# Six instead of four tables picked by one-hot products, 104 instead of 112 gathers, and a last block taken sample by sample

## The chip, the cores and the metric

One Trainium2 chip, one of its cores. The metric is the device time of one execution in microseconds, the median of the runs. All times below are microseconds unless marked ns.

## The reference

512 samples carry 32 ids each. For each sample 32 rows of 256 floats are looked up, the dots of all 496 pairs of rows are taken, 16 dense values are appended, and a small network gives one number.

```python
e = jnp.stack([tbl_0[ids[:, 0]], ..., tbl_31[ids[:, 31]]], axis=1)      # (512, 32, 256)
dots = jnp.einsum('bnd,bmd->bnm', e, e)
z = dots[:, iu, ju]                                  # i < j: 496 values
h = jnp.concatenate([z, dense_ctx], axis=1)          # (512, 512)
h = jnp.maximum(h @ W_top1 + b_top1, 0.0)            # (512, 512)
h = jnp.maximum(h @ W_top2 + b_top2, 0.0)            # (512, 256)
y = h @ W_top3                                       # (512, 1)
```

Everything is float32. The tables have 1000, 1250 or 12500 rows.

## The kernel before

**Two ways to look a row up.** Four fields with tables of 1000 rows (`PICKED`) are "picked": the whole table is loaded in 8 chunks of 128 rows, and for each chunk TensorE multiplies it by a one-hot matrix (chunk rows x 512 samples), which gives the rows of all samples already transposed, summed over chunks in PSUM. To stay exact the table is split into `high` (a float32r cast by ScalarE, L439) and `low` (the table minus `high`, by VectorE, L503, from a copy that ScalarE stages in PSUM, L444), with a product for each (`pick`, L265). VectorE makes the one-hot matrices (`one_hot`, L494). A "part" is 4 chunks: one load of 512 KB by SyncE (`load_part`, L195) in 3 slots, `high` and `low` in 2 slots. ScalarE copies the sums out (`copy_picked`, L450 and L451): the first 256 samples into `xt`, the rest into `later`; VectorE does so for the last field's second half (L576, L577).

The other 28 fields are gathered: each of GpSimd's 112 gathers (L235) fetches 128 rows, 4 fields of the 32 samples of a "block", into one of 32 slots of `x`. 7 gathers make a block, 16 blocks the batch. A gather beyond the 32nd waits until TensorE has turned the one 32 before it.

**From rows to dots.** TensorE transposes (`turn`, L249) two gathers a step (`STEPS`) into one of two PSUM banks; ScalarE copies each into `xt` (`copy_turned`, L429), a ring of 8 blocks; `turn` waits for the copy of the step two before it. For blocks 8 to 11 and 12 to 15 ScalarE must first bring the picked fields from `later` into the ring: `copy_later` (L462), two copies of 512 elements a partition. `dots(b)` (L289) multiplies pairs of samples of a block with themselves, 64 x 64, which also gives products across samples that are not wanted; `keep_pairs` (L514, VectorE) copies the wanted half of the wanted squares into `pairs` under a mask. `lay_out(t)` (L308) moves the pairs of a tile with small products by pieces of an identity so that they lie along partitions; `add_dense` (L529) adds the dense values; layers 1 to 3 follow (L320, L354) with `relu1`, `relu2` and `store_y` on VectorE. Tiles hold 4, 4, 4, 2 and 2 blocks. fp32 products are two instructions each in the profile, transposes one.

**The order on TensorE** is written out by hand: all parts of picking, with two turning steps ahead of the last two parts; then for each block b a turn, `dots(b - 1)`, more turns up to block b's gathers, and in between, tile by tile, `lay_out` (4 blocks after the tile's first), `layer1`, `layer2` and `layer3` one, two and three blocks later (L362 to L397). The last block's branch (L398 on) ends with layers of tile 3 among the last turns, `dots(15)`, `lay_out`, and the layers of the last tile. Each engine takes its instructions in order. ScalarE's copies of turned steps and `copy_later` stand in one queue: `copy_later(t)` comes after the copy whose number follows that of the step with the second gather of the quarter's last block (L482).

**SyncE's order**: row numbers, ids of the first picked field, `row_of`, parts 0 and 1, other ids, mask, the other parts as slots come free, then dense values and weights (in the slots of the parts), at the end `y`. **VectorE's start**: the row numbers' base is added (L556), `pairs` is zeroed (L562, two memsets of 2048 elements), then the one-hots.

Of the kernel before, what the change touches and what calls it, by code (L numbers as in the profile page):

```python
# [13 lines left out]
P = 128  # L14
# [6 lines left out]
PICKED = (1, 2, 4, 5)  # L21
# [4 lines left out]
PART_CHUNKS = 4  # L26
PARTS = CHUNKS // PART_CHUNKS
PART_SLOTS = 3
SPLIT_SLOTS = 2
HOT_SLOTS = 4  # L30

# [4 lines left out]
BLOCK_GATHERS = len(FETCHED) // QUAD  # L36
GATHERS = BLOCKS * BLOCK_GATHERS
X_SLOTS = 32

STEPS = tuple((g, g + 2) for g in range(0, GATHERS - 2, 2)) + ((GATHERS - 2, GATHERS - 1), (GATHERS - 1, GATHERS))  # L40
STEP_OF = {g: i for i, step in enumerate(STEPS) for g in range(*step)}

# [12 lines left out]
EARLY_STEPS = 2  # L55
# [8 lines left out]
def build(nc, tables, rows, picked, picks, row_of, kept, w1, dense, b1, w2, b2, w3, y):  # L64
# [6 lines left out]
    with ExitStack() as ctx:  # L71
# [9 lines left out]
        rows_in = sb("rows_in", [P, BLOCK_GATHERS + GATHERS], I32)  # L81
# [5 lines left out]
        later = sb("later", [P, HALVES, N_PICKED, SAMPLES - RING_SAMPLES])  # L87
# [7 lines left out]
        w1_sb = loads[:, 0:2, :].rearrange("p l w -> p (l w)").rearrange("p (c n) -> p c n", c=COLS)  # L95
        w2_sb = loads[:, 2, :].rearrange("p (c n) -> p c n", c=n1)

        kept_sb = sb("kept_sb", [P, DUO * FIELDS], I32)
# [19 lines left out]
        staged_wide = part_wide // 2  # L118

        rows_loaded = sem("rows_loaded")  # L120
# [9 lines left out]
        pairs_zeroed = sem("pairs_zeroed")  # L130
# [58 lines left out]
        def _(sp):  # L189
            def load_part(i):  # L190
                if i >= PART_SLOTS:

                    sp.wait_ge(staged, (i - PART_SLOTS + 1) * 2)
# [9 lines left out]
            sp.dma_start(rows_in[:, :], rows).then_inc(rows_loaded, 16)  # L203
# [3 lines left out]
            for i in range(1, n_parts):  # L207
                load_part(i)
                if i == 1:
# [3 lines left out]
            sp.wait_ge(staged, n_parts * 2)  # L213
# [11 lines left out]
        def _(pool):  # L225
# [5 lines left out]
            for g in range(GATHERS):  # L231
                if g >= X_SLOTS:

                    pool.wait_ge(turned, STEP_OF[g - X_SLOTS] + 1)
                nc.gpsimd.indirect_dma_start(  # L235
                    x[:, g % X_SLOTS, :], None, tables,
                    bass.IndirectOffsetOnAxis(rows_sb[:, g:g + 1], 0)).then_inc(gathered[g % X_SLOTS], 16)

        @block.tensor
        def _(pe):  # L240
# [12 lines left out]
            def pick(part):  # L253
                t, half = divmod(part, PARTS)
                pe.wait_ge(low_ready, (part + 1) * 2)
                if half == 0 and t >= 2:

                    pe.wait_ge(picked_ready, HALVES * (t - 1))
                for at in range(PART_CHUNKS):
                    i = part * PART_CHUNKS + at  # L260
                    pe.wait_ge(hot_ready, i + 1)
                    for h in range(HALVES):
                        for split in (high, low):
# [6 lines left out]
                    last_one.then_inc(hot_used, 1)  # L270

            def dots(b):
                pe.wait_ge(xt_ready, STEP_OF[(b + 1) * BLOCK_GATHERS - 1] + 1)
                if b == 0:
                    pe.wait_ge(picked_ready, N_PICKED * HALVES - 1)
                    pe.wait_ge(last_picked_ready, 1)
                if b >= RING and b % TILE_BLOCKS[0] == 0:
                    pe.wait_ge(later_ready, (b - RING) // TILE_BLOCKS[0] + 1)
                if b >= 2:

                    pe.wait_ge(pairs_ready, b - 1)

                wide = DUO * FIELDS
                for g in range(BLOCK_GROUPS):
                    for h in range(HALVES):
                        for u in range(GROUP // DUO):
                            first = b % RING * BLOCK + g * GROUP + u * DUO
                            ins = xt[:, h, first:first + DUO, :].rearrange("p s f -> p (s f)")
                            last_one = nc.tensor.matmul(  # L289
                                dots_ps[b % 2][u * wide:(u + 1) * wide, g * wide:(g + 1) * wide],  # L290
                                ins, ins, start=(h == 0), stop=(h == HALVES - 1))
                last_one.then_inc(dots_done, 1)

            def lay_out(t):


                pe.wait_ge(pairs_ready, FIRST_BLOCK[t + 1])
# [5 lines left out]
                for s in range(GROUP):  # L303
                    for upper in (True, False):
                        begin = s * FIELDS + (UPPER if upper else 0)
                        for q in range(QUARTERS):
                            first = s % DUO * FIELDS + q * COLS + (UPPER if upper else 0)
# [54 lines left out]
            for part in range(n_parts):  # L362
                pick(part)
                if part == n_parts - 2:
                    for _ in range(EARLY_STEPS):
                        turn(next(turning))

            def turn_next(b):

                for i in turning:  # L370
                    turn(i)
                    return i + 1 < len(STEPS) and STEPS[i + 1][1] <= (b + 1) * BLOCK_GATHERS

            for b in range(BLOCKS - 1):
# [4 lines left out]
                for t in range(TILES):  # L379
# [8 lines left out]
                    if b == FIRST_BLOCK[t + 1] + 1:  # L388
                        for n in range(n1):
                            if n == n1 // 2:  # L390
                                more = more and turn_next(b)
                            layer1(t, n)
                while more:
# [5 lines left out]
            layer3(last - 2)  # L399
            for n in range(n1):  # L400
                if n == n1 // 2:
                    turn_next(b)
                layer1(last - 1, n)
            turn_next(b)
            for n in range(n2):
                layer2(last - 1, n, all_chunks)
            turn_next(b)
            layer3(last - 1)
            dots(BLOCKS - 1)
            lay_out(last)  # L410
# [8 lines left out]
        def _(act):  # L419
            def copy_turned(i):  # L420
                act.wait_ge(turned, i + 1)
                for at, g in enumerate(range(*STEPS[i])):
                    b, o = divmod(g, BLOCK_GATHERS)
                    if b >= RING and (o == 0 or at == 0):

                        act.wait_ge(dots_done, b - RING + 1)
                    begin = b % RING * BLOCK
                    source = turned_ps[i % 2][:, at * HALVES * P:(at + 1) * HALVES * P]
                    last_one = nc.scalar.copy(  # L429
                        xt[:, :, begin:begin + BLOCK, o * QUAD:(o + 1) * QUAD],  # L430
                        source.rearrange("p (h s f) -> p h s f", h=HALVES, f=QUAD))
                last_one.then_inc(xt_ready, 1)

            def split_high(part):
# [5 lines left out]
                for i in range(2):  # L440
                    if part > 0:

                        act.wait_ge(low_ready, (part - 1) * 2 + i + 1)
                    nc.scalar.copy(staged_ps[i][:, :], loads[:, part % PART_SLOTS, i * staged_wide:(i + 1) * staged_wide]  # L444
                                   ).then_inc(staged, 1)

            def copy_picked(t, h):
                act.wait_ge(hot_used, (t + 1) * CHUNKS)
                sums = picked_ps[t % 2][h]
                nc.scalar.copy(xt[:, h, :, len(FETCHED) + t], sums[:, 0:RING_SAMPLES])  # L450
                nc.scalar.copy(later[:, h, t, :], sums[:, RING_SAMPLES:]).then_inc(picked_ready, 1)  # L451

            def copy_later(t):

                act.wait_ge(picked_ready, N_PICKED * HALVES - 1)
                act.wait_ge(last_picked_ready, 1)
                begin = (FIRST_BLOCK[t] - RING) * BLOCK
                wide = TILE_BLOCKS[0] * BLOCK

                act.wait_ge(dots_done, FIRST_BLOCK[t] - RING + TILE_BLOCKS[0])  # L460
                for h in range(HALVES):
                    last_one = nc.scalar.copy(xt[:, h, begin:begin + wide, len(FETCHED):],  # L462
                                              later[:, h, :, begin:begin + wide].rearrange("p t s -> p s t"))
                last_one.then_inc(later_ready, 1)

            for part in range(SPLIT_SLOTS):
                split_high(part)
            for part in range(n_parts):
                if part + SPLIT_SLOTS < n_parts:
                    split_high(part + SPLIT_SLOTS)  # L470
                if part == n_parts - 2:
                    for i in range(EARLY_STEPS):
                        copy_turned(i)
                if part % PARTS == PARTS - 1:
                    copy_picked(part // PARTS, 0)
                    if part < n_parts - 1:
                        copy_picked(part // PARTS, 1)
            for i in range(EARLY_STEPS, len(STEPS)):
                copy_turned(i)
                for t in range(RING // TILE_BLOCKS[0], SAMPLES // TILE):  # L480

                    if i == STEP_OF[(t * TILE_BLOCKS[0] - 1) * BLOCK_GATHERS + 1] + 1:  # L482
                        copy_later(t)

        @block.vector
        def _(dve):
# [10 lines left out]
            def split_low(part):  # L497

                dve.wait_ge(high_ready, part + 1)
                for i in range(2):  # L500
                    dve.wait_ge(staged, part * 2 + i + 1)
                    wide = slice(i * staged_wide, (i + 1) * staged_wide)
                    nc.vector.tensor_tensor(low[part % SPLIT_SLOTS][:, wide], staged_ps[i][:, :],  # L503
# [172 lines left out]
```

## Time and profile before

| | |
|---|---|
| median of 3 runs | 163.52 us (162.88 to 164.75) |
| profiled execution, its own time | 164.86 us |
| its span, first to last instruction | 163.0 us |
| TensorE busy, mean granted clock | 132.3 us (81%), 0.979 of full |
| GpSimd busy | 109.7 us (67%) |
| ScalarE busy | 61.9 us (38%) |
| VectorE busy | 53.4 us (33%) |

In the rows, PE is TensorE's products, DVE VectorE, ACT ScalarE, POOL GpSimd and SP SyncE; L265 is line 265 of the kernel. A slice is a fortieth of the span, 4.08 us, and a digit its busy share in tenths. The chain of waits is followed back from the last instruction: to what released it, or to the instruction before it on its engine. Idle time of an engine that is not on the chain costs nothing.

### The profile page before, as it was taken

The page shows a single profiled execution, that of the slowest core. Times are in us where ns is not written, and L with a number is a line of the kernel's source. Part 1 is how long each engine was busy: PE and PEld are TensorE (multiplying, and loading weights), DVE is VectorE, ACT ScalarE, POOL GpSimd, SP SyncE. Part 2 cuts the span into 40 slices and gives each one's busy share as a digit, 9 for nine tenths or more (in the row PEclk, how much of TensorE's full clock was granted, in tenths as well). Part 3 has the DMA queues.
Part 4 walks back from the last instruction along what each step waited for, and adds up shares of the span by engine and source line. Part 5 has one row for each costly group of instructions (what it writes and reads, how often), then busy time and mean ns, then how long its engine had stood idle before and what let it go on. Part 6 is the DMA issues. An engine that isn't in the chain of part 4 may idle for free.

```text
span 163.0 us, 4691 instructions
## 1 busy us (share of the span) xinstructions
PE 132.3 (81%) x2052; PEld 112.4 (69%) x2052; DVE 53.4 (33%) x109; ACT 61.9 (38%) x155; POOL 109.7 (67%) x118
## 2 busy tenths in 40 slices
PE   0049999999978789799895979989595988699964
PEld 0037777778767678798774869878484977487863
DVE  2946788786202111213220111232020121212243
ACT  3180595958235451232437123242713332203100
POOL 4877777777777777777777777777777777760000
PEclk9999999999999999999999699999999999969999
DMA  3898577446994333343333334333433333331000
GB/s 62 283 392 315 138 251 240 146 118 212 386 343 120 116 107 97 110 117 104 101 108 119 100 101 112 114 101 101 113 115 99 101 112 114 101 103 32 4 4 1
DMA packets 8134, 22.43 MB, mean 138 GB/s; under 512 B 2865, under 2 KB 2993, under 8 KB 7858
## 3 DMA queue, kind: packets, MB, share of 16 engines
q0 software_dynamic: 5376, 14.69, 29.9%
q1 hardware_dynamic: 2738, 7.45, 13.6%
q8 instruction: 16, 0.26, 0.6%
q14 instruction: 4, 0.03, 0.0%
HBM read 22.12 MB, written 0.00 MB: 136 GB/s over the span
## 4 chain that ended last, share of the span: by engine, by line
PE 65%; ACT 9%; DMA 8%; POOL 7%; issue 5%; DVE 2%; SPq 1%; POOLq 1%; DVEq 0%
PE dots_ps L289 19%; PE turned_ps L249 11%; PE dots_ps L265 11%; PE h_ps L320 9%; PE laid_ps L265 9%; POOL x L235 7%; ACT xt L429 7%; DMA x<-tables,rows_sb 5%; DMA loads<-picked 3%; PE laid_ps L308 3%; PE h_ps L354 1%; ACT xt L462 1%; DVE pairs L514 1%; DVE low L503 1%; POOLq L71 1%
## 5 line engine op out<-in xcount | busy, mean ns | idle before, releaser
L235 POOL DMA_INDIRECT x<-tables,rows_sb x112 | 109.0, 973 | 35.5 <-issue 28.9
L429 ACT COPY xt<-turned_ps 128x256 f32<-128x256 f32 x112 | 35.1, 382 | 71.1 <-PE turned_ps L249 71.1
L289 PE MATMUL dots_ps<-xt 128*64 128x64 f32 x1024 | 35.1, 230 | 10.6 <-ACT xt L429 10.6
L289 PEld LDWEIGHTS dots_ps<-xt 128*64 128x64 f32 x1024 | 32.8, 143 | 14.2 <-ACT xt L429 13.9
L249 PE MATMUL turned_ps<-ident,x 128*128 128x128 f32 x224 | 35.2, 287 | 5.3 <-DMA x<-tables,rows_sb 4.0
L249 PEld LDWEIGHTS turned_ps<-ident,x 128*128 128x128 f32 x224 | 24.8, 143 | 10.8 <-DMA x<-tables,rows_sb 4.6
L514 DVE COPY_PREDICATED pairs<-kept_sb,dots_ps 128x512 f32<-128x512 int32 x16 | 11.6, 727 | 57.2 <-PE dots_ps L289 52.0
L265 PE MATMUL dots_ps<-hot,high 128*128 128x512 f32 x32 | 13.9, 436 | 10.4 <-DVE low L503 10.4
L494 DVE TENSOR_SCALAR hot<-picks_sb,row_of_sb 128x512 fp32r<-128x512 int16 x32 | 15.7, 517 | 7.6 <-PE dots_ps L265 5.6
L265 PEld LDWEIGHTS dots_ps<-hot,high 128*128 128x128 f32 x32 | 6.6, 208 | 12.9 <-issue 10.4
L320 PE MATMUL h_ps<-z,loads 128*128 128x128 f32 (+1 forms) x176 | 14.7, 252 | 0.6 <-issue 0.6
L320 PEld LDWEIGHTS h_ps<-z,loads 128*128 128x128 f32 (+1 forms) x176 | 13.8, 167 | 1.1 <-issue 1.1
L439 ACT CAST high<-loads 128x1024 fp32r<-128x1024 f32 x8 | 8.4, 1050 | 16.0 <-PE dots_ps L265 8.5
L265 PE MATMUL dots_ps<-hot,low 128*128 128x512 f32 x32 | 13.3, 417 | 0.0
L265 PE MATMUL laid_ps<-hot,high 128*128 128x512 f32 x32 | 12.9, 403 | 0.0
L265 PE MATMUL laid_ps<-hot,low 128*128 128x512 f32 x32 | 12.5, 391 | 0.0
L503 DVE TENSOR_TENSOR low<-h_ps,high 128x512 fp32r<-128x512 f32 x16 | 10.3, 683 | 0.4 <-ACT h_ps L444 0.4
L538 DVE TENSOR_SCALAR h<-h_ps,b_sb 128x128 f32<-128x128 f32 (+1 forms) x17 | 4.5, 325 | 15.2 <-PE h_ps L320 15.2
L308 PE MATMUL laid_ps<-pairs,ident 128*32 128x128 f32 (+1 forms) x320 | 8.2, 255 | 1.3 <-DVE pairs L514 1.3
L444 ACT COPY h_ps<-loads 128x512 f32<-128x512 f32 x16 | 8.8, 583 | 0.0
L308 PEld LDWEIGHTS laid_ps<-pairs,ident 128*32 128x32 f32 x320 | 7.1, 111 | 2.4 <-DVE pairs L514 2.2
L320 PE MATMUL h_ps<-h,loads 128*128 128x128 f32 (+1 forms) x96 | 8.5, 252 | 0.2 <-DVE h L538 0.2
(37 smaller groups left out, 62.1 us busy)
## 6 DMA issues: line engine op xcount, KB each, us to landing
loads<-picked SPq DMA_DIRECT2D x8, 512.0 KB, 4.5
x<-tables,rows_sb POOLq DMA_INDIRECT x112, 2.8
dense_sb<-dense SPq DMA_DIRECT2D x1, 1024.0 KB, 5.4
loads<-w SPq DMA_DIRECT2D x1, 1024.0 KB
loads<-w SPq DMA_DIRECT2D x1, 512.0 KB
picks_sb<-picks SPq DMA_DIRECT2D x1, 384.0 KB, 7.2
picks_sb<-picks SPq DMA_DIRECT2D x1, 128.0 KB, 3.1
rows_in<-rows SPq DMA_DIRECT2D x1, 59.5 KB, 1.8
```

What stands on the lines that cost most here:

```text
L235: nc.gpsimd.indirect_dma_start(x[:, g % X_SLOTS, :], None, tables, bass.IndirectOffsetOnAxis(rows_sb[:, g:g + 1], 0)).then_inc(gathered[g ...
L249: last_one = nc.tensor.transpose(turned_ps[i % 2][:, to:to + P], x[:, g % X_SLOTS, h * P:(h + 1) * P], ident[:, UPPER:])
L265: last_one = nc.tensor.matmul(picked_ps[t % 2][h][:, :], split[part % SPLIT_SLOTS][:, begin:begin + P], hot[i % HOT_SLOTS][:, :], start=(i ...
L289: last_one = nc.tensor.matmul(dots_ps[b % 2][u * wide:(u + 1) * wide, g * wide:(g + 1) * wide], ins, ins, start=(h == 0), stop=(h == HALVE ...
L308: last_one = nc.tensor.matmul(laid_ps[t % 2][q * FIELDS:(q + 1) * FIELDS, s * wide:(s + 1) * wide], ident[:, begin:begin + FIELDS], pairs[ ...
L320: last_one = nc.tensor.matmul(out[part], weights[:, part], ins, start=start, stop=stop)
L429: last_one = nc.scalar.copy(xt[:, :, begin:begin + BLOCK, o * QUAD:(o + 1) * QUAD], source.rearrange("p (h s f) -> p h s f", h=HALVES, f=Q ...
L439: nc.scalar.copy(high[part % SPLIT_SLOTS][:, :], loads[:, part % PART_SLOTS, :]).then_inc(high_ready, 1)
L444: nc.scalar.copy(staged_ps[i][:, :], loads[:, part % PART_SLOTS, i * staged_wide:(i + 1) * staged_wide]).then_inc(staged, 1)
L494: nc.vector.tensor_scalar(hot[i % HOT_SLOTS][:, :], picks_sb[:, t, :], row_of_sb[:, c:c + 1], None, ALU.is_equal).then_inc(hot_ready, 1)
L503: nc.vector.tensor_tensor(low[part % SPLIT_SLOTS][:, wide], staged_ps[i][:, :], high[part % SPLIT_SLOTS][:, wide], ALU.subtract).then_inc( ...
L514: nc.vector.copy_predicated(pairs[t % 2][:, :, begin:begin + BLOCK_GROUPS], mask, dots_ps[b % 2][:, :].rearrange("p (g f) -> p f g", f=DUO ...
```

## The change

- **Picking.** Six fields (1, 2, 4, 5, 6, 8) are picked. A part is 2 chunks (256 KB), 6 load slots, 4 slots of `high` and `low`. `pick` issues all `high` products of a part before it waits for `low`. ScalarE stages a part with one copy of 512 elements. All sums go to `later`, which now holds all 512 samples; `copy_later` brings each quarter of 128 samples into `xt`: the first right after picking (fields 0 to 4 ahead of its end), quarters 1 to 3 with two copies of 768 elements each.
- **Gathers.** 26 fields remain: 24 in groups of four (6 gathers a block) and 2 "singles", gathered for 128 samples at once, first in each quarter: 104 gathers in all. The row numbers come in two transfers, the first for 12 gathers, each with its base beside it.
- **Turns.** Six steps are turned among the parts of picking. The last block's six gathers hold whole samples in order, a step each.
- **Last block.** The dots of blocks 14 and 15 are taken sample by sample (32 x 32, four samples side by side, 128 instructions a block); block 15's in six pieces among layer 1 and 2 of tile 3, as its gathers come. The last piece goes to another bank with a mask step of its own.
- **Start.** `pairs` is zeroed by a transfer instead of VectorE; the first part is loaded before the ids.

```diff
-PICKED = (1, 2, 4, 5)
+PICKED = (1, 2, 4, 5, 6, 8)
-PART_CHUNKS = 4
-PART_SLOTS = 3
-SPLIT_SLOTS = 2
+PART_CHUNKS = 2
+PART_SLOTS = 6
+SPLIT_SLOTS = 4
+BLOCK_QUADS = len(FETCHED) // QUAD
+GROUPED = BLOCK_QUADS * QUAD
+SINGLES = len(FETCHED) - GROUPED
+QUARTER_BLOCKS = P // BLOCK
+QUARTER_GATHERS = SINGLES + QUARTER_BLOCKS * BLOCK_QUADS
+GATHERS = SAMPLES // P * QUARTER_GATHERS
+FIRST_GATHERS = 12
+LAST_FROM = GATHERS - BLOCK_QUADS
+STEPS = tuple((g, min(g + 2, LAST_FROM)) for g in range(0, LAST_FROM, 2)) + tuple(
+    (g, g + 1) for g in range(LAST_FROM, GATHERS))
+LAST_SPLIT = (BLOCK_QUADS - 1) * P // GROUPED // (P // FIELDS)
-EARLY_STEPS = 2
+EARLY_PARTS = (12, 14, 16, 18, 20, 22)
...
+            first = 2 * FIRST_GATHERS
+            sp.dma_start(rows_in[:, 0:first], rows[:, 0:first]).then_inc(rows_loaded[0], 16)
+            load_part(0)
             load_picks(0, 1)
             sp.dma_start(row_of_sb[:, :], row_of).then_inc(row_of_loaded, 16)
-            load_part(0)
+            load_part(1)
+            load_part(2)
+            sp.dma_start(rows_in[:, first:], rows[:, first:]).then_inc(rows_loaded[1], 16)
...
             def pick(part):
...
-                pe.wait_ge(low_ready, (part + 1) * 2)
+                pe.wait_ge(high_ready, part + 1)
+                for split in (high, low):
+                    if split is low:
+                        pe.wait_ge(low_ready, part + 1)
+                    for at in range(PART_CHUNKS):
+                        i = part * PART_CHUNKS + at
+                        if split is high:
+                            pe.wait_ge(hot_ready, i + 1)
+                        for h in range(HALVES):
...
+            def group_dots(b, g, bank):
+                for h in range(HALVES):
+                    for s in range(GROUP):
+                        ins = xt[:, h, b % RING * BLOCK + g * GROUP + s, :]
+                        last_one = nc.tensor.matmul(
+                            bank[s * FIELDS:(s + 1) * FIELDS, g * FIELDS:(g + 1) * FIELDS],
+                            ins, ins, start=(h == 0), stop=(h == HALVES - 1))
+                return last_one
...
             b = BLOCKS - 1
+            layer3(last - 2)
             turn_next(b)
             dots(b - 1)
+            layer1(last - 1, 0)
             turn_next(b)
+            last_dots(0, 1)
+            layer1(last - 1, 1)
             turn_next(b)
+            last_dots(1, 2)
+            layer1(last - 1, 2)
+            turn_next(b)
+            last_dots(2, 4)
+            layer1(last - 1, 3)
+            turn_next(b)
+            last_dots(4, 5)
+            layer2(last - 1, 0, all_chunks)
+            turn_next(b)
+            last_dots(5, LAST_SPLIT)
+            layer2(last - 1, 1, all_chunks)
+            last_dots(LAST_SPLIT, BLOCK_GROUPS)
+            lay_out(last)
             layer3(last - 1)
...
+            def copy_later(quarter, first, end):
+                if quarter * QUARTER_BLOCKS >= RING:
+                    act.wait_ge(dots_done, (quarter + 1) * QUARTER_BLOCKS - RING)
+                to = quarter * P % RING_SAMPLES
                 for h in range(HALVES):
+                    last_one = nc.scalar.copy(
+                        xt[:, h, to:to + P, len(FETCHED) + first:len(FETCHED) + end],
+                        later[:, h, first:end, quarter * P:(quarter + 1) * P].rearrange("p t s -> p s t"))
...
+            for i in range(copied, len(STEPS)):
                 copy_turned(i)
+                for quarter in range(1, SAMPLES // P):
+                    if i == STEP_OF[first_gather(quarter * QUARTER_BLOCKS - 1) + 1] + 1:
+                        copy_later(quarter, 0, N_PICKED).then_inc(later_ready, 1)
```

## Rows read from the trace of the kernel before

**Rows 1.** The page's 40 slices: TensorE's busy tenths and its granted clock.

```profile
PE   0049999999978789799895979989595988699964
PEclk9999999999999999999999699999999999969999
```

**Rows 2.** Groups by line and shape: count, busy us, mean ns; idle before, releasers.

```profile
L235 POOL DMA_INDIRECT x<-tables,rows_sb x112 | 109.0, 973 | 35.5 <-issue 28.9 <-PE turned_ps L249 4.9 <-DVE rows_sb L556 1.7
...
L494 DVE TENSOR_SCALAR hot<-picks_sb,row_of_sb 128x512 fp32r<-128x512 int16 x32 | 15.7, 517 | 7.6 <-PE dots_ps L265 5.6 <-PE laid_ps L265 2.0
...
L503 DVE TENSOR_TENSOR low<-h_ps,high 128x512 fp32r<-128x512 f32 x16 | 10.3, 683 | 0.4 <-ACT h_ps L444 0.4
...
L462 ACT COPY xt<-later 128x512 f32<-128x512 f32 x4 | 4.1, 1093 | 0.0
```

**Rows 3.** GpSimd's timeline, first and last gather: start us, length us.

```profile
3.16 1.10 POOL L235 DMA_INDIRECT x<-tables,rows_sb  x1 [1.67 <-DVE rows_sb L556]
...
145.00 0.94 POOL L235 DMA_INDIRECT x<-tables,rows_sb  x1 [0.30 <-issue]
```

**Rows 4.** The chain in order of time, to 48 us: start, us, what.

```profile
1.20 0.42 SPq L199
...
2.13 5.24 DMA loads<-picked
...
10.43 9.37 PE dots_ps L265 x32
...
27.56 7.78 PE dots_ps L265 x32
...
39.23 0.87 PE turned_ps L249 x8
...
43.80 0.68 ACT xt L450
...
45.85 2.08 PE dots_ps L289 x64
```

**Rows 5.** The chain from 63 to 84 us.

```profile
63.17 1.96 PE laid_ps L308 x64
...
69.08 0.59 PE turned_ps L249 x4
...
71.46 0.44 PE turned_ps L249 x4
71.90 1.79 PE h_ps L320 x16
...
74.16 0.66 ACT xt L429 x2
...
78.86 0.89 PE h_ps L320 x8
...
83.60 0.53 PE h_ps L354 x4
```

**Rows 6.** The waits (us in total, times, longest) and the chain at 137 us.

```profile
PE turned_ps L249 <- DMA x<-tables,rows_sb: 4.0, 5, 1.0
...
137.49 3.85 DMA x<-tables,rows_sb
```

**Rows 7.** Timeline of ScalarE and the chain, around the copy from later.

```profile
85.28 2.07 ACT L462 COPY xt<-later 128x512 f32<-128x512 f32 x2
...
87.95 2.95 PE L289 MATMUL dots_ps<-xt 128*64 128x64 f32 x64 [1.84 <-ACT xt L429]
...
90.90 1.05 PE turned_ps L249 x4
```

**Rows 8.** The chain from 148 us to the last layers.

```profile
148.94 1.10 PE h_ps L320 x32
...
154.95 0.72 DVE pairs L514
...
155.72 1.10 PE laid_ps L308 x64
...
157.41 0.69 PE h_ps L320 x16
```

More of the change, by code:

```diff
@@ L253, in pick @@
             def pick(part):
-                t, half = divmod(part, PARTS)
-                pe.wait_ge(low_ready, (part + 1) * 2)
-                if half == 0 and t >= 2:
+                t = part // PARTS
+                if part % PARTS == 0 and t >= 2:
                     pe.wait_ge(picked_ready, HALVES * (t - 1))
[L259 to L263, printed above, removed]
+                pe.wait_ge(high_ready, part + 1)
[7 more added lines that the diff above has]
+                        for h in range(HALVES):
                             begin = at * DIM + h * P
@@ new lines, in last_dots @@
+            def last_dots(first, end):
+                b = BLOCKS - 1
+                pe.wait_ge(xt_ready, STEP_OF[LAST_FROM + (end * GROUP * GROUPED - 1) // P] + 1)
+                if first == 0:
+                    pe.wait_ge(pairs_ready, b - 1)
+                if end == BLOCK_GROUPS:
+                    pe.wait_ge(pairs_ready, b)
+                for g in range(first, end):
+                    last_one = group_dots(b, g, dots_ps[(b + 1) % 2 if end == BLOCK_GROUPS else b % 2])
+                if end >= LAST_SPLIT:
+                    last_one.then_inc(dots_done, 1)
@@ L363, in _ @@
                 pick(part)
-                if part == n_parts - 2:
-                    for _ in range(EARLY_STEPS):
-                        turn(next(turning))
+                if part in EARLY_PARTS:
+                    turn(next(turning))
             def turn_next(b):
@@ L378, in _ @@
                     more = more and turn_next(b)
-                for t in range(TILES):
+                for t in range(last - 1):
                     if b == FIRST_BLOCK[t + 1]:
@@ L392, in _ @@
                             layer1(t, n)
+                if b == BLOCKS - 2:
+                    lay_out(last - 1)
                 while more:
@@ L439, in split_high @@
                 nc.scalar.copy(high[part % SPLIT_SLOTS][:, :], loads[:, part % PART_SLOTS, :]).then_inc(high_ready, 1)
[L440 to L445, printed above, removed]
+                if part >= 2:
+                    act.wait_ge(low_ready, part - 1)
@@ L447, in copy_picked @@
+                nc.scalar.copy(staged_ps[part % 2][:, :], loads[:, part % PART_SLOTS, :]).then_inc(staged, 1)
             def copy_picked(t, h):
                 act.wait_ge(hot_used, (t + 1) * CHUNKS)
[L449 to L460, printed above, removed]
+                nc.scalar.copy(later[:, h, t, :], picked_ps[t % 2][h][:, :]).then_inc(picked_ready, 1)
@@ L461, in copy_later @@
+            def copy_later(quarter, first, end):
+                act.wait_ge(picked_ready, HALVES * end if end < N_PICKED else HALVES * N_PICKED - 1)
+                if end == N_PICKED:
+                    act.wait_ge(last_picked_ready, 1)
+                if quarter * QUARTER_BLOCKS >= RING:
+                    act.wait_ge(dots_done, (quarter + 1) * QUARTER_BLOCKS - RING)
+                to = quarter * P % RING_SAMPLES
                 for h in range(HALVES):
-                    last_one = nc.scalar.copy(xt[:, h, begin:begin + wide, len(FETCHED):],
-                                              later[:, h, :, begin:begin + wide].rearrange("p t s -> p s t"))
@@ L584, in _ @@
                     keep_pairs(b - 1)
-                for t in range(TILES):
+                for t in range(last):
                     if b == FIRST_BLOCK[t + 1]:
@@ L614, with by_gather @@
     fetched = [tables[f] for f in FETCHED]
-    base = np.cumsum([0] + [t.shape[0] for t in fetched[:-1]]).astype(np.int32)
-    base = np.tile(base.reshape(BLOCK_GATHERS, QUAD).T, (BLOCK, 1))
-    rows = ids[:, list(FETCHED)].reshape(BLOCKS, BLOCK, BLOCK_GATHERS, QUAD)
-    rows = rows.transpose(1, 3, 0, 2).reshape(P, GATHERS)
+    bases = np.cumsum([0] + [t.shape[0] for t in fetched[:-1]]).astype(np.int32)
+    def by_gather(values):
+        columns = []
+        for quarter in range(SAMPLES // P):
+            part = values[quarter * P:(quarter + 1) * P]
+            columns.append(part[:, GROUPED:])
+            grouped = part[:, :GROUPED].reshape(QUARTER_BLOCKS, BLOCK, BLOCK_QUADS, QUAD)
+            columns.append(grouped.transpose(1, 3, 0, 2).reshape(P, QUARTER_BLOCKS * BLOCK_QUADS))
+        columns = np.concatenate(columns, axis=1)
+        columns[:, LAST_FROM:] = values[-BLOCK:, :GROUPED].reshape(BLOCK_QUADS, P).T
+        return columns
+    given = by_gather(ids[:, list(FETCHED)])
+    base = by_gather(np.tile(bases, (SAMPLES, 1)))
     picked = np.zeros((N_PICKED, P * CHUNKS, DIM), tables[0].dtype)
```

213 lines of the change are left out of this document (121 added, 92 removed).

## The prediction

> **What bounds the kernel now.** I first read the page's 40 slices. TensorE is at 7 to 9 tenths from the fourth slice to the last but two, and its granted clock falls in two slices only [rows 1]: this engine is near its bound, and a gain elsewhere counts only where TensorE waits for it. The groups of instructions name the second engine: 112 gathers of 0.97 us each on GpSimd, 109.0 us busy [rows 2]. Its timeline has the first start at 3.16 and the last at 145.00, a mean of 1.28 us from start to start; the last ones stand 0.95 + 0.30 = 1.25 us apart [rows 3]. I then followed the chain in order of time. It has three stages. Picking is a TensorE stage: 10.43 to 43.80, 32 products per 7.78 us [rows 4]. From the first dots at 45.85 to about 112 the chain still runs over TensorE (dots, turns, layers), since picking left it behind the gathers [rows 4, 5]. After that TensorE has caught up and the chain goes through gathers, with the five waits for their transfers (4.0 us) all there, and a landing 3.85 us after the gather's start [rows 3, 6]. The last gather therefore lands near 148.9, and TensorE reaches its turn later, behind queued layer work. The last view is the timeline around 85 us: one ScalarE copy pair from `later` takes 2.07 us, dots behind it wait 1.84 us, and they then take 2.95 us for the usual 2.09, with the next turns at 1.05 for 0.60; that is the slice whose granted clock is 0.6, a mean of the 2.4 and 1.2 GHz levels [rows 1, 5, 7]. Such a wait thus costs its length and about 1.4 us more (0.87 for the dots, 0.45 for the turns, 0.1 for the laying out).
>
> **Gathers.** Each quarter of 128 samples takes 2 + 4 x 6 = 26 of them, 104 in all for 112. If the first starts at 3.0, and 2 us of the present disturbances (141.8 - 111 x 1.25 = 3.1) stay, the last starts at 3.0 + 103 x 1.25 + 2 = 133.8 and lands at 137.6, 11 us earlier than now. Moving the zeroing of `pairs` to a transfer, and splitting the row numbers, at most take the 3.1 us away; no wait is left for them to shorten if TensorE is later than that, as comes out below.
>
> **Picking.** 6 fields x 8 chunks x 2 halves x 2 splits make 192 products for 128, at 0.243 us [rows 4]. The start: the first part now lands 5.24 us after its issue at 2.13. It is half the size and is issued second, at 1.20; between half of 5.24 and all of it after that gives 3.8 to 6.4. I take 5.0, nearer the whole as part of the time is no transfer, and 0.7 for the smaller cast and its hand-off: first product at 5.7. The subtraction (0.68 us, [rows 2]) and the staged copy of the same 512 elements ahead of it go beside the four high products (0.97 us at full clock, more before it rises), so no more than some 0.4 us of them shows, once. Then 192/32 x 7.78 = 46.7, the slow first 3 us as now (9.37 - 7.78 = 1.6), and six early turns at 0.87/2 = 2.6: picking ends at 56.6, 12.8 later than now. VectorE needs 2 x 0.52 + 0.68 = 1.7 us for a part in which TensorE needs 1.94 [rows 2, 4], so it keeps up; if every part's hand-off showed 0.2 us, 24 parts would add 4.8. The low bound is 0, as 0.243 is TensorE's own spacing. Loads have six slots of 1.94 us ahead of them against 5.24 for a larger one.
>
> **To the first dots.** ScalarE has to lay 5 fields of the first 128 samples into `xt`: 2 x 640 elements, at 1.093 us for 512 [rows 2], so 2 x 1.37 = 2.7. It begins after the copy of the last early turn, 56.6 - 1.94 + 0.7 = 55.4, and with the copy of the sixth field (0.4) ends at 58.5. First dots at 58.6, for 45.85 [rows 4]. The weights are asked for when the last part is staged, near 50; at present they and the mask hold no TensorE work, and the first mask may come as late as the third dots at 68.
>
> **The blocks.** The twelve gathers turned early and the even count (6) of gathers per block take the small waits for ScalarE away: dots then need a step with another turn behind it (now a copy of 0.66 us stands alone before most dots, [rows 5]). What a tile of four blocks has on TensorE: dots 4 x 2.09, 13 turns at 0.44 to 0.60 (7.0 in all, [rows 5]), laying out 1.96, layer 1 2 x 1.79, layer 2 2 x 0.89, layer 3 0.53; 23.2 in all. And a new stall: the copy from `later` is now made for quarters 1, 2 and 3, each 2 x 768 elements instead of 2 x 512, so 2.07 x 1.5 = 3.1 us. It stands in ScalarE's queue after step 11, 24 or 37, and dots 3, 7 and 11 need step 12, 25 or 38, which is behind it. TensorE has one more turn to do, then stands for about 2.8 us (now 1.84 for 2.07), and pays the clock's 1.4 us after it. Now there are two such copies, and the second falls into the time when gathers are awaited anyway. With 0.5 for the remaining small waits a tile takes 23.2 + 2.8 + 1.4 + 0.5 = 27.9. From dots 0 to dots 4, without the layers and with 10 turns: 8.4 + 5.8 + 2.0 + 2.9 + 1.4 + 0.6 = 21.1. So dots 4 start at 79.7, dots 8 at 107.6, dots 12 at 135.5 (now 67.0 for dots 4).
>
> Do gathers ever hold this up? Dots 12 need gathers landed by about 118. Does TensorE hold the gathers up? Gather 44 wants to start at 60, and its buffer is free when step 6 is turned, at 57.2; later ones have more room. So TensorE is the bound from end to end, and GpSimd stands idle at the end.
>
> **The last blocks.** From dots 12: dots 12 and 13 4.2; turns 44 to 49 2.8; layers 1 and 2 of tile 2 5.4; layer 3 0.5; laying out 1.1; dots 14 in the new form; layer 1 of tile 3 2 x 1.10 [rows 8] and layer 2, of half the size, 1.3; five single turns 1.25; dots 15. The new form has 64 products of 32 columns on four column groups, 128 instructions, for 64. No row shows it. The laying out of a short tile has 64 instructions on four column groups with 64 columns in 1.10 us, 17 ns each; this is nearest and gives 2.2 us; as slow as the present dots' 32.6 ns it is 4.2, and with time by columns alone half of 2.2. I take 2.2. Sum 23.2: last dots end at 158.7. This uses turns done between the layers, so ScalarE's two or three small copies for a gather lie beside about 1.1 us of products.
>
> *A rule against this:* the Trainium skill, "TensorE: Matmul & The Clock Gate", section "Wait — 56ns, not 53.3ns?", puts a floor of about 25 ns under the start-to-start distance of small matmuls. The 17 ns just named is below it, so the trace disagrees for four column groups. By the Trainium skill's floor each of the two new dots would take 128 x 25 ns = 3.2 us.
>
> **The end.** Mask for two groups only and its hand-offs 0.35 (now 0.72 + 0.06), laying out 1.10, dense addition up to layer 1 0.6, and from there as now, 157.41 to 163.0, 5.6 [rows 8]. Span 158.7 + 7.65 = 166.4. Against 163.0 that is +3.4. The profiled execution took 164.86 with 1.86 around its span, and would become 168.2; the median of the runs shown is 163.52, 1.34 below it, and becomes **166.9 us**. In short: picking +12.8, 16 fewer transposes -2.4, a shorter last step -2, one stall more and longer ones +3.5; the remainder, -8.5, is in waits for gathers and for single copies that go.
>
> **Rivals.**
> *The clock stays up* over the three stalls. For: between picking and dots 0 TensorE now stands 1.2 us (2.05 less two turns, [rows 4]) without a slow stretch after it. Against: 1.84 us dropped it [rows 7]. Worth 3 x 1.4 = 4.2: 162.7.
> *The quarter copies are cheap*, at a cost by instruction and not by element: 0.7 us each, so stalls of 1.2 us that cost no clock; 3 x (1.6 + 1.4) = 9.0 less: 157.9. It decides on the other side as soon as a pair takes under 1.8 us. Against: 512 elements from `later` take 1.09 us where 512 elements of VectorE's plain comparison take 0.52, so elements do count [rows 2].
> *Picking is fed too slowly*, by 0.2 us for each part, or the first part lands later: +4.8, with gather 44 then 2 us late but still hidden: 171.7.
> *Small products do not get faster with fewer columns*: between 17 ns and the present dots' 32.6 ns, in the middle at 25, adds 2 x 1.0 for both blocks: 168.9. The Trainium skill's floor (the page and section named above) would give the same.
> That the gathers still decide is excluded unless TensorE saves over 10 us.
>
> **Chances.** Forecast 0.50 (alone 164.5 to 169), clock up 0.17, cheap copies 0.13, slow feed 0.12, slow small products 0.08. Below 161.9 and above 165.1 a difference of 1% can be told from none. Faster: the cheap copies and a little of the clock case, 0.17; within 1%: the rest of it and the forecast's low edge, 0.23; slower 0.60. Range 160.8 to 170.5.
>
> **What would show it.** First product at 5.7, picking's end at 56.6, dots 0 at 58.6; last gather at about 134 with over 15 us until its turn; three TensorE waits of 2.8 us at dots 3, 7 and 11, each with slow dots after it; dots 12 at 135.5; 2.2 us for the new dots. A TensorE that waits for gathers after 120, or no slow dots, would make the prediction wrong.

## The result and the profile after

The changed kernel takes 166.22 us, the median of four runs (165.38 to 167.12); the kernel before took 163.20 beside it. The ratio is 1.016 (95% interval 1.010 to 1.022): slower, by 1.0 to 2.2%. Some executions of a kernel fall in a slower state of the chip; ratios and their intervals, here and below, leave those out, and medians hold them. The profiled execution has a span of 165.3 us, 2.3 more than before.

The page's slices first, TensorE, its granted clock and GpSimd:

```profile
PE   0598999999999879489999939999967999997984
...
POOL 4777777777777777777777777777777750000000
PEclk9999999999999999969999996999997899999999
```

GpSimd ends seven slices before the span does, and TensorE is busy to the end. The last gather's row:

```profile
134.18 0.95 POOL L267 DMA_INDIRECT x<-tables,rows_sb  x1 [0.30 <-issue]
```

Before, the granted clock fell in two places [rows 1]; now it falls in three, at 70, 98 and 125 us. The chain of waits of the changed kernel, the part up to the first dots (start, us, what):

```profile
5.45 9.79 DMA picks_sb<-picks
...
15.27 0.50 DVE hot L605
...
15.90 7.55 PE laid_ps L300 x32
23.46 7.25 PE dots_ps L300 x32
...
53.47 0.65 ACT xt L521 x2
54.12 2.46 ACT xt L565 x2
56.58 0.28 ACT xt L587
...
56.95 2.08 PE dots_ps L328 x64
```

This answers to [rows 4]. 32 products take 7.25 us for 7.78. TensorE's timeline has the last product of picking at 54.19, 1.08 us long: picking ends at 55.3, 11.5 us later than at 43.80, and the first dots start at 56.95 for 45.85, 11.1 us later. The ids of the other fields land 9.79 us after their issue and hold the one-hots up, which TensorE feels as 0.53 us.

The timelines of ScalarE and of TensorE around the three quarter copies (start, length, what; in brackets the idle time before and who ended it):

```profile
67.35 2.92 ACT L565 COPY xt<-later 128x768 f32<-128x768 f32 x2
...
94.42 2.93 ACT L565 COPY xt<-later 128x768 f32<-128x768 f32 x2
...
121.46 2.92 ACT L565 COPY xt<-later 128x768 f32<-128x768 f32 x2
```

```profile
70.88 3.30 PE L328 MATMUL dots_ps<-xt 128*64 128x64 f32 x64 [2.70 <-ACT xt L521]
74.10 0.97 PE L281 MATMUL turned_ps<-ident,x 128*128 128x128 f32 x4
...
97.96 3.10 PE L328 MATMUL dots_ps<-xt 128*64 128x64 f32 x64 [2.55 <-ACT xt L521]
100.99 1.12 PE L281 MATMUL turned_ps<-ident,x 128*128 128x128 f32 x4
...
124.98 2.87 PE L328 MATMUL dots_ps<-xt 128*64 128x64 f32 x64 [2.54 <-ACT xt L521]
127.78 1.12 PE L281 MATMUL turned_ps<-ident,x 128*128 128x128 f32 x4
```

This is the pattern of [rows 7], three times: TensorE waits for the copies of a turn that stand behind a quarter copy, 7.8 us in all, and the dots after it take 2.87 to 3.30 us instead of 2.02 to 2.09. The three dots are 3.1 us longer together and the turns after them 1.2.

The tail, from the chain of the changed kernel:

```profile
146.71 1.23 PE dots_ps L337 x82
147.94 0.61 PE h_ps L382 x14
148.55 1.16 issue
149.71 0.27 PE h_ps L382 x2
...
156.45 0.44 PE dots_ps L337 x32
...
156.92 0.31 DVE pairs L629
...
157.27 1.27 PE laid_ps L370 x64
...
162.04 0.40 issue
```

The mask between last dots and laying out is 0.31 for 0.72 us [rows 8], as the change means it. The new dots of block 14 take 1.23 us (the timeline counts 128 instructions in them), and in the middle of a layer TensorE stands for 1.16 us without any wait that the profile shows. The same happens in block 1's dots, after 43 of their 64 instructions, for 0.94 us, and in the last tile's layers for 0.40 us.

The groups of the waits and of the later copies:

```profile
L565 ACT COPY xt<-later 128x768 f32<-128x768 f32 x6 | 8.8, 1515 | 0.0
```

```profile
PE dots_ps L328 <- ACT xt L521: 8.1, 4, 2.7
```

No wait of TensorE for a gather is left, against the 4.0 us of [rows 6].

### The profile page after: what moved, and what is told of

Its sections match the earlier page's. It is cut to its first block, busy times and chain, and to the rows that moved or that the text cites. A ratio compares the mean times of both kernels' runs of the same rounds, so it can differ in the third digit from the quotient of the medians.

```text
span 165.3 us, 5158 instructions
## 1 busy us (share of the span) xinstructions
PE 143.6 (87%) x2228; PEld 123.9 (75%) x2228; DVE 61.4 (37%) x133; ACT 78.1 (47%) x181; POOL 101.5 (61%) x110
## 4 chain that ended last, share of the span: by engine, by line
PE 76%; ACT 9%; DMA 6%; issue 4%; SPq 3%; DVE 1%; ACTq 0%
PE dots_ps L328 19%; PE turned_ps L281 14%; PE h_ps L382 13%; PE laid_ps L300 12%; PE dots_ps L300 9%; DMA picks_sb<-picks 6%; ACT xt L565 6%; PE laid_ps L370 5%; ACT xt L521 3%; PE dots_ps L337 2%; SPq L217 2%; PE dots_ps L382 1%; PE turned_ps L382 1%; PE h_ps L416 0%; DVE hot L605 0%
## 5 line engine op out<-in xcount | busy, mean ns | idle before, releaser
L267 POOL DMA_INDIRECT x<-tables,rows_sb x104 | 100.8, 969 | 32.8 <-issue 28.6
L521 ACT COPY xt<-turned_ps 128x256 f32<-128x256 f32 x90 | 28.7, 379 | 54.3 <-PE turned_ps L281 54.3
L629 DVE COPY_PREDICATED pairs<-kept_sb,dots_ps 128x512 f32<-128x512 int32 (+3 forms) x17 | 11.3, 668 | 49.0 <-PE dots_ps L328 41.6
L605 DVE TENSOR_SCALAR hot<-picks_sb,row_of_sb 128x512 fp32r<-128x512 int16 x48 | 23.0, 506 | 10.2 <-PE laid_ps L300 2.8
L545 ACT CAST high<-loads 128x512 fp32r<-128x512 f32 x24 | 15.0, 623 | 12.2 <-DMA loads<-picked 11.9
L612 DVE TENSOR_TENSOR low<-h_ps,high 128x512 fp32r<-128x512 f32 x24 | 16.3, 679 | 0.6 <-ACT h_ps L549 0.6
L549 ACT COPY h_ps<-loads 128x512 f32<-128x512 f32 x24 | 14.1, 588 | 2.1 <-DVE low L612 2.1
L565 ACT COPY xt<-later 128x768 f32<-128x768 f32 (+1 forms) x8 | 11.4, 1472 | 0.0
L300 PEld LDWEIGHTS dots_ps<-hot,low 128*128 128x128 f32 x48 | 9.6, 200 | 2.2
L300 PEld LDWEIGHTS laid_ps<-hot,low 128*128 128x128 f32 x48 | 8.9, 188 | 2.1 <-DVE low L612 0.2
```

The source lines that it names most:

```text
L267: nc.gpsimd.indirect_dma_start(x[:, g % X_SLOTS, :], None, tables, bass.IndirectOffsetOnAxis(rows_sb[:, g:g + 1], 0)).then_inc(gathered[g ...
L300: last_one = nc.tensor.matmul(picked_ps[t % 2][h][:, :], split[part % SPLIT_SLOTS][:, begin:begin + P], hot[i % HOT_SLOTS][:, :], start=(i ...
L521: return nc.scalar.copy(xt[:, :, begin:begin + BLOCK, o * QUAD:(o + 1) * QUAD], source.rearrange("p (h s f) -> p h s f", h=HALVES, f=QUAD))
L545: nc.scalar.copy(high[part % SPLIT_SLOTS][:, :], loads[:, part % PART_SLOTS, :]).then_inc(high_ready, 1)
L549: nc.scalar.copy(staged_ps[part % 2][:, :], loads[:, part % PART_SLOTS, :]).then_inc(staged, 1)
L565: last_one = nc.scalar.copy(xt[:, h, to:to + P, len(FETCHED) + first:len(FETCHED) + end], later[:, h, first:end, quarter * P:(quarter + 1) ...
```

## The experiments

**Quarter copies in ScalarE's gaps.** TensorE's blocks all have a turn and then dots of 2.1 us, during which ScalarE has only that turn to copy. The edit puts each single copy there:

```diff
+LATER_AT = {8: (1, 0), 10: (1, 1), 20: (2, 0), 23: (2, 1), 33: (3, 0), 36: (3, 1)}
...
-                for quarter in range(1, SAMPLES // P):
-                    if i == STEP_OF[first_gather(quarter * QUARTER_BLOCKS - 1) + 1] + 1:
-                        copy_later(quarter, 0, N_PICKED).then_inc(later_ready, 1)
+                if i in LATER_AT:
+                    quarter, h = LATER_AT[i]
+                    last_one = copy_later(quarter, 0, N_PICKED, (h,))
+                    if h == HALVES - 1:
+                        last_one.then_inc(later_ready, 1)
```

> The changed kernel, with each quarter's two copies from `later` put singly after steps 8 and 10, 20 and 23, 33 and 36, where ScalarE is idle while TensorE does dots. Theory (the three quarter copies hold TensorE 7.8 us in all and cost another 4.6 us of low clock): all three stalls go, the granted clock stays at its upper level from 10 us on, the span is 165.3 - 12.4 = 152.9, which is 0.935 of the kernel before. Rival (TensorE soon meets the gathers, the last of which lands near 138): the second half of the gain turns into waits for gathers, span 158 to 160. Rival (a copy of 1.5 us does not fit beside dots of 2.1 us and the next turn's copy is late): each of six places costs 0.5 us, span 156.

Measured: 156.14 us, ratio 0.951 (0.945 to 0.957) to the kernel before, span 154.4. The clock row of its page:

```profile
PEclk9999999999999999999999999999999999999999
```

The three stalls and all slow stretches are gone (mean granted clock 1.0 for 0.969), and the span falls by 10.9 of the expected 12.4. The first rival fails, as TensorE has no wait for gathers; of the second rival's 3 us, 0.6 show (dots wait for copies 0.9 us in all, for 0.3 beside the three stalls). The rest of what is missing is spread too: TensorE waits 0.94 us for the ids (0.53), 1.1 for masks ahead of laying out (0.4), and two of the waits without a releaser take 2.8 together (2.1).

**One of the two copies moved.** As above, with

```diff
+LATER_AT = {8: (1, 0), 11: (1, 1), 20: (2, 0), 24: (2, 1), 33: (3, 0), 37: (3, 1)}
```

> As the kernel with copies in the gaps, but the second copy of each quarter stands where the change had it, so that dots 3, 7 and 11 wait for one copy of 1.46 us instead of two. This asks what a short wait of TensorE costs. Theory: three waits of about 1.15 us; if a wait that short leaves the clock up, the span is 152.9 + 3.5 = 156.4 with no slow dots; if it drops the clock as the waits of 2.6 us do, 3 x 1.5 more, 161. The row of the kernel before that has 1.84 us and then slow dots, and its 1.2 us ahead of dots 0 without, leave both open; I expect 156.4.

Measured: 158.70 us, ratio 0.968 (0.961 to 0.975), span 157.2, 2.8 above the kernel with both moved. A row of its TensorE timeline:

```profile
69.09 2.09 PE L329 MATMUL dots_ps<-xt 128*64 128x64 f32 x64 [1.31 <-ACT xt L522]
```

The dots after a wait of 1.31 us have their usual length, so the clock stays up; its mean is 1.0. But the length of the last wait alone does not decide. Here are one row of the kernel with two slots (below) and one of the kernel before:

```profile
105.38 2.09 PE L328 MATMUL dots_ps<-xt 128*64 128x64 f32 x64 [2.54 <-ACT xt L521]
```

```profile
142.56 2.94 PE L289 MATMUL dots_ps<-xt 128*64 128x64 f32 x64 [0.74 <-ACT xt L429]
```

The first has a wait of 2.54 us and dots of the usual length. The second is the other slow slice of [rows 1]: slow dots behind waits of 0.88 and 0.74 us with a short turn between them. In the kernel with four fields a wait of 1.83 us is followed by dots of 3.56 us, and one of 1.84 by dots of 2.09.

**Order of the products.**

```diff
-                pe.wait_ge(high_ready, part + 1)
-                for split in (high, low):
-                    if split is low:
-                        pe.wait_ge(low_ready, part + 1)
-                    for at in range(PART_CHUNKS):
...
+                pe.wait_ge(low_ready, part + 1)
+                for at in range(PART_CHUNKS):
+                    i = part * PART_CHUNKS + at
+                    pe.wait_ge(hot_ready, i + 1)
+                    for h in range(HALVES):
+                        for split in (high, low):
...
```

> The changed kernel with high and low products taken in turn inside a part, as before the change. Theory (the order of the products itself sets their spacing: 0.2285 us when four high ones follow each other, 0.243 in turn): picking is 192 x 0.0145 = 2.8 us longer, and first low products wait for the first subtraction: span 168.3. Rival (the spacing comes from the smaller parts or from less contention): no difference, span 165.3 plus at most 1 us at the start.

Measured: 167.11 us, ratio 1.014 (1.006 to 1.022), span 165.9. Its chain:

```profile
16.36 7.25 PE laid_ps L297 x32
23.62 7.25 PE dots_ps L297 x32
```

The same 7.25 us: my theory falls. The order of the products moves the first one, from 5.80 to 6.97 us; at the second field 0.46 us of that is left, as no wait for the ids follows. In the timeline of the kernel before, TensorE's weight load waits for `low` at six of the eight parts:

```profile
19.75 0.19 PEld L265 LDWEIGHTS laid_ps<-hot,high 128*128 128x128 f32 x1 [0.37 <-DVE low L503]
...
23.64 0.19 PEld L265 LDWEIGHTS laid_ps<-hot,high 128*128 128x128 f32 x1 [0.39 <-DVE low L503]
```

Its products inside a part stand about 0.228 us apart; 0.243 is that and this wait.

**Two slots of `high` and `low`** (`SPLIT_SLOTS = 2`).

> The changed kernel with 2 instead of 4 slots of `high` and `low`, parts still of 2 chunks. The spacing of the picking products fell from 0.243 to 0.2266 us with the change, and their order was not the reason. Theory (with two slots the next part's subtraction comes too late, so that TensorE waits 0.3 to 0.4 us at each part, as the kernel before did at each of its 8): waits come back at each of the 24 parts and picking is 6 to 9 us longer, span 171 to 174. Rival (the part's size alone matters): no waits, span 165.3.

Measured: 172.95 us, ratio 1.047 (1.040 to 1.055), span 172.3. The span came near what the theory gave, but not for its reason: TensorE's products still follow each other without a wait at the parts (at 24.98, 25.89, 26.80 us). The chain shows two other things:

```profile
20.93 13.21 DMA loads<-picked
34.17 0.63 ACT high L545
...
58.91 10.58 DMA w_sb<-w
69.66 0.72 DVE pairs L629
70.53 2.09 PE dots_ps L328 x64
```

A load comes late once, and TensorE stands 2.0 us; and since the last part is staged later, the weights and with them the first mask come late, at 69.66 (60.34 in the changed kernel), so that dots 2 wait 1.68 us for `pairs`. A wait without a releaser in block 1's dots takes 2.24 us for 0.94. So the slots serve the loads and the staging. That the smaller parts give the closer spacing is argued and not shown: it rests on the two orders and two depths that did not change 0.2266; a kernel of larger parts with the new order was not run.

**The change without its two more picked fields.**

```diff
-PICKED = (1, 2, 4, 5, 6, 8)
+PICKED = (1, 2, 4, 5)
-EARLY_PARTS = (12, 14, 16, 18, 20, 22)
+EARLY_PARTS = (4, 6, 8, 10, 12, 14)
```

and one more turn ahead of the last piece of dots.

> All of the change except the two more picked fields: four picked, 28 gathered, 112 gathers, no singles, six early turns among the 16 parts. Theory (picking on TensorE is what made it slower, gathers bound the end when it is short): picking ends at 55 - 64 x 0.2285 = 40.5, the last gather starts at 2.9 + 111 x 1.25 + 2.5 = 144.2 and lands at 148; its turn, copy, last dots, mask, laying out and layers take 10 us: span 158 to 160, faster than before by 2 to 3%. Rival (other parts of the change, such as the three quarter copies of now 2 x 512 elements, made it slower): 164 or more.

Measured: 162.21 us, ratio 0.991 (0.987 to 0.995), span 160.7. Its waits:

```profile
PE dots_ps L328 <- ACT xt L522: 9.0, 10, 1.8
POOL x L267 <- PE turned_ps L281: 4.0, 13, 0.3
PE dots_ps L337 <- ACT xt L503: 2.3, 4, 0.6
PE turned_ps L281 <- DMA x<-tables,rows_sb: 6.5, 11, 1.0
```

It is faster than the kernel before, by about 1%, and 4 us below the changed one: the two fields, with the larger quarter copies that come with them, are what made the change slower. This holds with the copies where the change put them; four fields with the copies in the gaps were not run. The span of 160.7 is 0.7 to 2.7 us above what I gave, since with seven gathers a block a step straddles blocks, dots again wait for the copy right before them (2.3 us in the last block alone), and TensorE waits for gathers.

**The same move in the kernel before.** Its two quarter copies go singly after steps 21, 24, 35 and 38.

> The kernel before with its two copies from `later` (per half quarter of the batch, 2 x 512 elements) put singly after steps 21 and 24, 35 and 38. Theory (before the change TensorE waits for gathers from 112 us on, so that a stall ahead of that is given back): the stall of 1.84 us and the slow dots at 88 us go, TensorE meets the gathers some 3 us earlier, the last gather still starts at 145, and the time stays within 1% of 163.2. Rival (a stall counts wherever it stands): 3 to 4 us less, 160.

Measured: 163.74 us, ratio 1.002 (0.997 to 1.006): no difference. The stall of 1.84 us is gone (dots 7 start at 85.78 for 87.95), but TensorE meets the gathers earlier, waits for them 4.6 us for 4.0, and the clock falls there, though none of these waits is longer than 1.30 us. The last gather starts at 144.96 for 145.00. Its chain:

```profile
112.42 2.75 DMA x<-tables,rows_sb
115.66 3.56 PE dots_ps L290 x64
119.93 4.12 DMA x<-tables,rows_sb
125.27 3.18 PE dots_ps L290 x64
```

**Five picked fields, copies in gaps.** `PICKED = (1, 2, 4, 5, 6)`, 108 gathers, early turns after parts 8 to 18, and one more wait ahead of dots 0.

> Five picked fields instead of six (27 gathered, 108 gathers), with the later copies in the gaps as in e1. Theory (TensorE bounds with six and gaps, gathers with four): 32 products fewer take 7.3 us off TensorE, 4 more gathers add 1.2 us of turns; the last gather starts at 139 and lands at 143, and 8 to 10 us of work follow it: span 151 to 153, a little better than six with gaps (154.4) as the two bounds nearly meet. Rival (TensorE's order ties it to late gathers from 100 us on, as with four picked): 155 to 157.

Measured: 157.40 us, ratio 0.962 (0.957 to 0.967), span 155.7. The rival holds: three singles a quarter make the steps straddle blocks, ScalarE holds dots up 5.4 us in all, gathers 2.4, and the chain goes through gathers in two stretches, from 98 to 111 and from 118 to 134 us. Six fields are better by about 1%; the intervals of the two ratios just touch.

**The new dots twice** (each sum made a second time).

> The changed kernel with each sample-by-sample dots product of blocks 14 and 15 made twice (the second sum replaces the first). This measures the cost of the new form. By the trace of the changed kernel, 1.2 us for the 128 instructions of block 14 and 1.9 for block 15 in its six pieces: span +2.5 to +3.1, 168. By the forecast's 17 ns an instruction +4.4. By the Trainium skill's floor of about 25 ns (TensorE: Matmul & The Clock Gate, section on the 56 ns gap) +6.4.

Measured: 172.63 us, ratio 1.052 (1.043 to 1.060). From its TensorE timeline:

```profile
145.47 1.41 PE L337 MATMUL dots_ps<-xt 128*32 128x32 f32 x143
148.43 1.17 PE L337 MATMUL dots_ps<-xt 128*32 128x32 f32 x113 [1.55 <-issue]
149.53 0.68 PE L382 MATMUL h_ps<-z,loads 128*64 128x64 f32 x14
152.53 0.27 PE L382 MATMUL h_ps<-z,loads 128*64 128x64 f32 x2 [2.32 <-issue]
```

None of the three numbers was right. Block 14's products take 1.34 + 1.17 = 2.5 us for 256 instructions, 9.8 ns each, so the products themselves cost what the trace of the changed kernel said. But by the two ratios (1.052 and 1.016) the time rose by 5.8 us, 23 ns for each of the 256 instructions more. The waits without a releaser grew: 1.55, 2.32, 1.40 and 0.68 us here in the last part, for 1.16 and 0.40 there. Most of what such small instructions cost beside their own time is in these waits.

**Last dots together.** Groups 0 to 5 of block 15 in one piece instead of five.

> The changed kernel with block 15's dots not spread among the layers of tile 3: groups 0 to 5 at once after the last turn and half of layer 2, groups 6 and 7 at the end as before. Theory (TensorE is busy to the end, so that work put in between only changes its order): no gain lost, the same span within 0.7 us, perhaps 0.5 less since small groups of products cost more for each than large ones (16 against 10 ns). Rival (spreading hides ScalarE's small copies for the last gathers): 1 to 2 us more.

Measured: 167.27 us, ratio 1.019 (1.010 to 1.027), for 1.016 of the changed kernel: no difference that can be told. The 96 instructions take 1.03 us in one piece and 0.33, 0.33, 0.46, 0.33 and 0.33 in five. No gain from spreading them among the layers can be told; the waits without a releaser sum to 3.6 us here for 2.5, which would hide a difference of a microsecond.

**Both waits at the start.** As with the copies in the gaps, and

```diff
-                if i == PART_SLOTS - 1:
+                if i == PART_SLOTS - 3:
                     load_picks(1, N_PICKED)
...
+                if part in (17, 19):
+                    copy_later(0, 0, N_PICKED - 2, (part // 18,))
...
-            copy_later(0, 0, N_PICKED - 1)
+            copy_later(0, N_PICKED - 2, N_PICKED - 1)
```

> As e1 (copies from `later` in the gaps), with two more edits at the start: the ids of fields 2 to 6 are loaded after part 3 instead of part 5, and fields 1 to 4 of the first quarter are laid into `xt` after parts 17 and 19 instead of behind picking. Theory (TensorE is the bound throughout, so what it waits at these two places comes off the end): 0.9 us at 15 us and 0.8 us ahead of dots 0, span 154.4 - 1.7 = 152.7. Rival (the earlier ids delay parts 4 and 5, or the extra ScalarE work delays casts): 154.4 or more.

Measured: 155.19 us, ratio 0.944 (0.938 to 0.951), span 151.8: the fastest of all. The interval overlaps that of the first experiment, so a gain over it is likely, not certain. Of the two edits one worked. The wait ahead of dots 0 is gone: they start at 56.23 for 57.00. The wait for the ids is gone too, but the second transfer of row numbers now lands later, VectorE's one-hots stand behind it, and TensorE waits here instead:

```profile
10.43 1.17 PE L302 MATMUL dots_ps<-hot,high 128*128 128x512 f32 x4 [0.72 <-DVE hot L610]
```

The rest of the 2.6 us between the two spans lies in the waits without a releaser, 0.86 us here for 2.8, which neither edit was meant to change.

## Why the prediction was right

166.9 was forecast and 166.22 measured. Step by step, the profile beside the forecast:

| step | forecast | measured |
|---|---|---|
| first product | 5.7 | 5.80 |
| end of picking | 56.6 | 55.3 |
| dots 0 | 58.6 | 56.95 |
| dots 4, 8, 12 | 79.7, 107.6, 135.5 | 78.9, 105.9, 133.0 |
| last gather starts | 133.8 | 134.18 |
| three waits of dots | 2.8 each | 2.70, 2.55, 2.54 |
| block 14's new dots | 2.2 | 1.23 |
| last dots end | 158.7 | 156.9 |
| from there to the end | 7.65 | 8.4 |
| span | 166.4 | 165.3 |

- **Picking on TensorE against gathers on GpSimd** was the core: 11.1 us later into the dots, 10.8 us earlier with the last gather (145.00 to 134.18), and the second gain is not used. The four-field kernel shows it from the other side.
- **The term of picking was mis-sized.** I took 0.243 us for "TensorE's own spacing". It held a wait for `low` at the parts that is gone in the changed kernel, probably with the smaller parts; 0.2266 x 192 is 43.5 for 46.7. The waits of the weight load, which the profile lists as an engine of its own (PEld), would have told me. A slower first field (9.57 us, 2.3 above 7.25, where 1.6 was taken) and a wait for ids of 0.53 us gave some of it back.
- **The quarter copies** were right in mechanism and size, and moving them took 10.9 us off the span. The rival in which they are cheap fails: 1.52 us for 768 elements.
- **The clock** fell after each of the three waits, as forecast, and cost about 1.4 us each (4.3 for dots and turns). There was luck in this. With the same three waits in the kernels with two slots and with doubled dots the clock fell at the first and the third and stayed up at the second (2.54 us, then dots of 2.09 and 2.08), with a wait of 1.31 us it stayed up, and in the kernel before and its variant with single copies it also fell behind gathers' waits of 1.30 us and less. So the forecast's step from one row with 1.84 us to "such a wait costs 1.4 us" was too simple, and what decides beside the length of a wait stays open.
- **The new dots were mis-sized**: 9.6 ns for each of block 14's instructions, 16 ns in pieces of 16, where 17 was taken. The rival of slow small products is excluded for the products, not for the kernel's time, which rose by 23 ns for each instruction more when they were doubled. The Trainium skill's floor of about 25 ns ("TensorE: Matmul & The Clock Gate", "Wait — 56ns, not 53.3ns?") does not hold here from one instruction to the next, 9.6 ns with four column groups side by side.
- **Waits without a releaser were no term at all**: 0.94, 1.16 and 0.40 us, 2.5 in sum. The span is 1.1 us below the forecast: 1.65 less up to dots 0 and 0.9 less from there to dots 12, then 0.75 more to the end of the last dots and 0.75 more behind them. Without these waits it would have been 3.6 below. That the total is so close is luck.
- The whole last part, sample by sample and spread, gains its 0.4 us at the mask and about 1 us at the products. If the waits of 1.16 and 0.40 us belong to its small instructions, it pays all of that back; this was not tested by itself.

## What to carry over

When two engines share the work, a piece moved off one is paid at the other's price: the last gather came 11 us earlier, and the engine that had to pick instead was already behind. Then look for what holds the engine that is now the bound: here six copies in a badly chosen place cost more (10.9 us) than the change had lost, though in the kernel before the same move was worth nothing. A wait's length alone did not tell whether slow products follow it. And read a mean spacing against the spacing inside a run of equals before calling it an engine's own.

## What was not expected of the hardware

TensorE stops where no semaphore that the profile shows holds it. Seven of the eight kernels with six fields do so in block 1's dots after 43 of 64 instructions, for 0.54 to 2.24 us, and all eight do so 14 instructions behind block 14's small products, for 0.58 to 2.32 us.

The profile of DMA queues lists instruction packets of 16 KB: 17 in the changed kernel, 19 in the one with doubled dots, which has 512 more instructions with their weight loads. In windows of the changed kernel's trace such packets start at 59.3, 146.9 and 160.1 us, and TensorE goes on at 62.0, 149.7 and 162.4. The same 2.2 to 2.8 us lie between the start of a packet and the end of each of these stops in all the kernels. In the last experiment the packet comes at 56.3 us, 4 us ahead of the place in block 1's dots, and TensorE does not stop there.

So TensorE most likely runs out of instructions and waits for this packet. That is read from the times of the packets; no run changed them alone, and what makes a packet late stays open.
